# Attention scores as 64-row products in the two halves of the array, with one copy of K

## What was changed

Score products of both passes contract 64 rows: the even head uses rows 0 to 63 of the array, the odd head rows 64 to 127, through `tile_position`. K is kept once, with ones in rows 48 and 49 of each half, so one eviction replaces two. In the second pass the order of products inside a unit alternates between even and odd heads. The first pass has 12 units in place of 11, since the last one, which held all four heads, is split by parity. The causal mask was one bf16 product of 128 rows for each unit; it becomes two fp32r products of 64 rows, the second of which covers only the right half of the diagonal block.

```diff
--- before.py
+++ after.py
@@ -69,6 +69,7 @@
     FC = F // P
     SLOTS = NT + E - 1
     NG = 4
+    HALF = P // 2
     SCALE = float(HD) ** -0.5
     assert (D, HD, S, TB, KC, E, F) == (256, 16, 512, 4, 2, 8, 512)
 
@@ -97,8 +98,7 @@
 
         q_op = [at(f"q_op{b}", [P, 8, S], F32R, (32 + 32 * b) * KB) for b in range(NB)]
 
-        k_op = [[at(f"k_even{b}", [P, 8, S], F32R, (48 + 32 * b) * KB),
-                 at(f"k_odd{b}", [P, 8, S], F32R, (188, 16)[b] * KB)] for b in range(NB)]
+        k_op = [at(f"k_op{b}", [P, 8, S], F32R, (48 + 32 * b) * KB) for b in range(NB)]
         sgu_raw = at("sgu_raw", [P, KC, F2], F32, 32 * KB)
         sgu_lo = at("sgu_lo", [P, KC, F2], F32R, 32 * KB)
         sdn_raw = at("sdn_raw", [P, FC, D], F32, 40 * KB)
@@ -139,6 +139,8 @@
         bv_bc = at("bv_bc", [P, D], F32, 185 * KB)
         rw_sb = at("rw_sb", [P, D], F32, 186 * KB)
         bqk_raw = at("bqk_raw", [P, P], F32, 187 * KB)
+        ident_h = at("ident_h", [P, 2, P], F32R, 196 * KB)
+        mask = at("mask", [P, 2, P], F32R, 197 * KB)
         small = [204 * KB]
 
         def little(name, shape, dt, size):
@@ -150,13 +152,10 @@
             return t
 
         ident = little("ident", [P, P], F32, 4)
-        ident_b = little("ident_b", [P, P], BF16, 2)
-        mask = little("mask", [P, P], BF16, 2)
         mT_hi = little("mT_hi", [16, P], F32R, 4)
         mT_lo = little("mT_lo", [16, P], F32R, 4)
         bqk = little("bqk", [P, 4], F32, 4)
-        k_rows = little("k_rows", [P, 2], F32, 4)
-        k_ones = little("k_ones", [P, 2], F32, 4)
+        k_ones = little("k_ones", [P, 1], F32, 4)
         stats = little("stats", [P, NT, 6], F32, 4)
         mv = little("mv", [P, NT, 2], F32, 4)
         var_e = little("var_e", [P, NT], F32, 4)
@@ -265,7 +264,7 @@
 
 
         LAG = 3
-        M_BANKS = 11
+        M_BANKS = 12
 
         def qk_units(b, mts):
             return [(f"QK{b}{mt}", "AD") for mt in mts]
@@ -275,8 +274,7 @@
 
         def op_units(b, pairs, alone=False):
 
-            return [u for p in pairs for u in ((f"SQ{b}{p}", "D" if p % 2 and not alone else "A"),
-                                               (f"SK{b}{p}", "A" if alone else "AD"))]
+            return [u for p in pairs for u in ((f"SQ{b}{p}", "A"), (f"SK{b}{p}", "A" if alone else "D"))]
 
         x_units = [[(f"X{b}{kc}", "AD") for kc in range(KC)] for b in range(NB)]
         first_units = [(f"W{i}", "AD") for i in range(3)] + [("WO", "AD"), ("RW", "AD")]
@@ -335,15 +333,15 @@
         def m_plan():
 
             return [([0], 3), ([1], 3), ([2], 3), ([3], 3), ([0], 2), ([1], 2), ([2], 2), ([3], 2),
-                    ([0, 2], 1), ([1, 3], 1), ([0, 2, 1, 3], 0)]
+                    ([0, 2], 1), ([1, 3], 1), ([0, 2], 0), ([1, 3], 0)]
 
         def st_plan(u):
 
             if u < 2:
                 return [(2 * u + i, 0, i, 0) for i in range(2)]
             if u < 4:
-                return [(2 * (u - 2) + i, kt, i, c) for i in range(2) for kt, c in ((3, 0), (1, P))]
-            return [(2 * i + k, 2, i, 256 * k) for i in range(2) for k in range(2)]
+                return [(2 * (u - 2) + i, kt, i, c) for kt, c in ((3, 0), (1, P)) for i in range(2)]
+            return [(2 * k + i, 2, i, 256 * k) for k in range(2) for i in range(2)]
 
         def pt_place(j, kt):
 
@@ -410,9 +408,9 @@
                     sp.wait_ge(st_filled, 5 * NG)
                     sp.dma_start(sgu_raw[:, :, :], shared_gate_up.rearrange("(k p) n -> p k n", p=P)).then_inc(shared_loaded, 16)
                     sp.dma_start(sdn_raw[:, :, :], shared_down.rearrange("(k p) n -> p k n", p=P)).then_inc(shared_loaded, 16)
-                    load_wgu((E - 1,))
                     sp.dma_start(bo_bc[:, :], row_broadcast(bout, 0, D)).then_inc(bo_loaded, 16)
 
+            load_wgu((E - 1,))
             sp.wait_ge(st_filled, 5 * GROUPS)
             wdn_v = wdn_sb[:, :].rearrange("p (e k n) -> p e k n", e=E, k=FC)
             for e in range(E):
@@ -476,9 +474,8 @@
             pool.iota(left_sb, [[-P, NT]], base=NT * P, channel_multiplier=-1,
                       allow_small_or_imprecise_dtypes=True).then_inc(consts_ready, 1)
             step(pool.memset(sel[:, :, :, :].bitcast(F32), 0.0))
-            step(pool.memset(mask[:, :], 0.0))
-            step(pool.memset(ident_b[:, :], 0.0))
-            step(pool.memset(k_rows[:, :], 1.0))
+            step(pool.memset(mask[:, :, :].bitcast(F32), 0.0))
+            step(pool.memset(ident_h[:, :, :].bitcast(F32), 0.0))
             step(pool.memset(v_sb[:, :, :, 16:32], 1.0))
             pool.wait_ge(pool_step, steps)
 
@@ -487,19 +484,18 @@
                 view = sel_v[:, m, :, 16 * part:16 * part + 16]
                 step(pool.affine_select(out=view, in_=view.bitcast(F32), compare_op=ALU.not_equal, fill=1.0,
                                         base=0, pattern=[[-16, 8], [-1, 16]], channel_multiplier=1))
-            step(pool.affine_select(out=ident_b[:, :], in_=ident_b[:, :], compare_op=ALU.not_equal, fill=1.0,
-                                    base=0, pattern=[[-1, P]], channel_multiplier=1))
-            step(pool.affine_select(out=mask[:, :], in_=mask[:, :], compare_op=ALU.is_ge, fill=NEG,
-                                    base=0, pattern=[[-1, P]], channel_multiplier=1))
-            step(pool.affine_select(out=k_rows[:, 0:1], in_=k_rows[:, 0:1], compare_op=ALU.is_ge, fill=0.0,
-                                    base=63, pattern=[[0, 1]], channel_multiplier=-1))
-            step(pool.affine_select(out=k_rows[:, 1:2], in_=k_rows[:, 1:2], compare_op=ALU.is_ge, fill=0.0,
-                                    base=-64, pattern=[[0, 1]], channel_multiplier=1))
-
-            for r in (48, 49):
+            for r in range(2):
+                rows = slice(HALF * r, HALF * r + HALF)
+                pool.wait_ge(pool_step, steps)
+                step(pool.affine_select(out=ident_h[rows, :, :], in_=ident_h[rows, :, :].bitcast(F32), compare_op=ALU.not_equal,
+                                        fill=1.0, base=0, pattern=[[HALF, 2], [-1, P]], channel_multiplier=1))
+                step(pool.affine_select(out=mask[rows, :, :], in_=mask[rows, :, :].bitcast(F32), compare_op=ALU.is_ge,
+                                        fill=NEG, base=0, pattern=[[HALF, 2], [-1, P]], channel_multiplier=1))
+
+            for r in (48, 49, HALF + 48, HALF + 49):
                 pool.wait_ge(pool_step, steps)
                 step(pool.affine_select(out=k_ones[:, :], in_=k_ones[:, :], compare_op=ALU.not_equal, fill=1.0,
-                                        base=-r, pattern=[[-64, 2]], channel_multiplier=1))
+                                        base=-r, pattern=[[0, 1]], channel_multiplier=1))
             pool.wait_ge(pool_step, steps)
             pool.memset(rmax[:, :, :], 0.0).then_inc(consts_ready, 1)
             rstd_of(slice(TB, 2 * TB))
@@ -598,11 +594,8 @@
                     prep_unit(name, qk_hi[:, i, :], bank, bias=bqk[:, i:i + 1])
                 if kind == "SQ" and prep.who[name] == "A":
                     prep_unit(name, q_op[b][:, i, :], bank)
-                if kind == "SK":
-                    act.wait_ge(prep_filled, prep.filled(name))
-                    if prep.who[name] == "A":
-                        act.activation(k_op[b][1][:, i, :], bank, ACT.Identity, bias=k_ones[:, 1:2], scale=k_rows[:, 1:2])
-                    prep_unit(name, k_op[b][0][:, i, :], bank, bias=k_ones[:, 0:1], scale=k_rows[:, 0:1])
+                if kind == "SK" and prep.who[name] == "A":
+                    prep_unit(name, k_op[b][:, i, :], bank, bias=k_ones[:, 0:1])
 
             for name, _ in first_units[5:]:
                 if name == "SQ00":
@@ -848,13 +841,9 @@
                                                 bank[:, D * n:D * n + D].rearrange("p (h d) -> p h d", d=HD),
                                                 bv_bc[:, :].rearrange("p (h d) -> p h d", d=HD), ALU.add)
                     ins.then_inc(prep_dve, 1)
-                if kind == "SQ" and prep.who[name] == "D":
+                if kind == "SK" and prep.who[name] == "D":
                     dve.wait_ge(prep_filled, prep.filled(name))
-                    dve.tensor_copy(q_op[b][:, i, :], bank).then_inc(prep_dve, 1)
-                if kind == "SK" and "D" in prep.who[name]:
-                    dve.wait_ge(prep_act, prep.emptied(name, "A"))
-                    dve.tensor_scalar(k_op[b][1][:, i, :], bank, k_rows[:, 1:2], k_ones[:, 1:2],
-                                      ALU.mult, ALU.add).then_inc(prep_dve, 1)
+                    dve.tensor_scalar(k_op[b][:, i, :], bank, k_ones[:, 0:1], None, ALU.add).then_inc(prep_dve, 1)
 
             for name, _ in first_units[5:]:
                 if name == "SQ00":
@@ -1272,12 +1261,17 @@
                     if n >= 2:
                         pe.wait_ge(m_reduced, n - 1)
                     w = P * (qt + 1)
```

(19 more changed lines are left out.)

## The program it belongs to

```python
qkv = jnp.einsum('bsh,oh->bso', x, Wqkv) + bqkv
scores = jnp.einsum('bhqd,bhkd->bhqk', q, k) * scale
scores = jnp.where(causal, -jnp.inf, scores)
attn = jax.nn.softmax(scores, axis=-1)
out = jnp.einsum('bhqk,bhkd->bhqd', attn, v)
```

## Where the time went without the edit

| what | value |
| --- | --- |
| time, median of three | 302.22 us |
| span of the profiled execution | 301.9 us |
| TensorE matmul busy | 256.9 us (85%), 1545 matmuls |
| VectorE busy | 205.8 us (68%) |
| ScalarE busy | 159.8 us (53%) |
| GpSimd busy | 105.3 us (35%) |
| chain that ended last | PE 54%, DVE 18%, POOL 9%, DMA 6% |
| 100 to 120 us | PE busy 20.00, DVE 13.76, ACT 11.04, POOL 4.92 us |
| 40 to 60 us | PE busy 19.01, DVE 13.62, ACT 16.70 us |

### One profiled run, no edit

How to read it: one execution, slowest core, us unless ns; L and a number is a source line. 1 busy time by engine, 2 the same in 40 slices (tenths; PEclk the granted TensorE clock), 3 DMA queues, 4 the chain that set the end, 5 groups by cost and what they waited for, 6 DMA issues and landing times.

```text
span 301.9 us, 4628 instructions
## 1 busy us (share of the span) xinstructions
PE 256.9 (85%) x1545; PEld 196.1 (65%) x1545; DVE 205.8 (68%) x421; ACT 159.8 (53%) x236; POOL 105.3 (35%) x157
## 2 busy tenths in 40 slices
PE   0669899987999999998889799945879999999940
PEld 0559667654665665674678697844758888888830
DVE  2885766786666775568657828633649999999840
ACT  1313488877565565778461554461645757475400
POOL 1920000001322232335411100724626767676762
PEclk9959999999999999999799989995999999999996
DMA  7899991000744728000196300456213323232100
GB/s 244 185 83 134 134 259 44 4 3 1 257 143 167 279 48 323 3 2 0 12 350 198 115 25 2 171 108 211 103 53 92 109 70 117 66 104 70 53 25 0
DMA packets 20095, 32.97 MB, mean 109 GB/s; under 512 B 1880, under 2 KB 12904, under 8 KB 20072
## 3 DMA queue, kind: packets, MB, share of 16 engines
q1 hardware_dynamic: 17104, 27.28, 34.2%
q0 software_dynamic: 1744, 4.20, 4.5%
q10 hardware_dynamic: 1224, 1.19, 1.2%
HBM read 22.43 MB, written 11.02 MB: 111 GB/s over the span
## 4 chain that ended last, share of the span: by engine, by line
PE 54%; DVE 18%; POOL 9%; DMA 6%; issue 6%; ACT 5%; DVEq 0%; ACTq 0%; POOLq 0%
PE ps L1176 45%; PE ps L1318 5%; POOL rstd L473 4%; POOL xs_dram L547 2%; DVE row_sb L802 2%; DMA xs_dram<-row_sb,pos_u 2%; DVE wsl_lo L1143 2%; DMA row_sb<-L_attn_x 2%; DMA ysh_dram<-ysh_sb,pos_u 1%; DVE stats L792 1%; PE ps L1328 1%; DVE h_sb L1106 1%; PE ps L1345 1%; POOL out L565 1%; ACT pT L619 1%
## 5 line engine op out<-in xcount | busy, mean ns | idle before, releaser
L876 DVE TENSOR_REDUCE rmax<-ps 128x1 f32<-128x512 f32 (+3 forms) x88 | 54.1, 638 | 20.5 <-PE ps L1176 18.5
L519 POOL TENSOR_SCALAR_AFFINE_SELECT pT<-pT 128x512 f32<-128x512 f32 (+1 forms) x40 | 22.0, 552 | 104.5 <-ACT pT L619 104.5
L619 ACT ACTIVATE pT<-ps 128x1024 f32<-128x1024 f32 x40 | 40.7, 1026 | 26.5 <-PE ps L1176 26.5
L1143 DVE TENSOR_TENSOR wsl_lo<-wgu_sb,wsl_hi 128x1024 fp32r<-128x1024 f32 x30 | 37.9, 1270 | 2.6 <-ACT wsl_hi L742 2.6
L473 POOL TENSOR_TENSOR rstd<-var_e,mhalf 128x1 f32<-128x1 f32 (+1 forms) x21 | 26.7, 1271 | 34.6 <-DVE var_e L798 26.6
L646 ACT ACTIVATE silu_sb<-ps 128x512 f32<-128x512 f32 x23 | 13.7, 597 | 43.3 <-PE ps L1176 43.3
L1176 PE MATMUL ps<-wsl_hi,xinT_hi 128*128 128x512 f32 x60 | 28.0, 467 | 4.1 <-DVE xinT_lo L1136 3.2
L742 ACT ACTIVATE wsl_hi<-wgu_sb 128x1024 fp32r x30 | 30.3, 1065 | 1.5 <-issue 1.5
L1176 PE MATMUL ps<-wdn_sb,rhT 128*128 x120 | 28.4, 380 | 0.9 <-ACT rhT L646 0.9
L1176 PEld LDWEIGHTS ps<-wdn_sb,rhT 128*128 128x128 f32 x120 | 22.6, 189 | 4.7 <-issue 1.2
L1318 PE MATMUL ps<-pT,v_sb 128*32 128x512 f32 (+3 forms) x256 | 22.0, 441 | 2.7 <-POOL pT L519 2.3
(11 more groups left out here) (174 smaller groups left out, 610.7 us busy)
## 6 DMA issues: line engine op xcount, KB each, us to landing
wgu_sb<-L_ffn_w_gate_up SPq DMA_DIRECT2D x8, 1024.0 KB, 6.1
wdn_sb<-L_ffn_w_down SPq DMA_DIRECT2D x8, 512.0 KB, 7.7
xs_dram<-zero_sb SPq DMA_DIRECT2D x1, 3847.5 KB, 33.8
xin<-xs_dram SPq DMA_DIRECT2D x15, 256.5 KB, 2.8
ysh_dram<-zero_sb SPq DMA_DIRECT2D x1, 1920.0 KB, 38.2
ysh_in<-ysh_dram SPq DMA_DIRECT2D x15, 128.0 KB, 2.2
row_sb<-L_attn_x SPq DMA_DIRECT2D x2, 512.0 KB, 6.4
sgu_raw<-L_ffn_shared_gate_up SPq DMA_DIRECT2D x1, 1024.0 KB, 5.0
```

Source lines behind the costliest of these rows:

```text
L519: pool.affine_select(out=view, in_=view, compare_op=ALU.is_ge, fill=0.0, base=0, pattern=pattern, channel_multiplier=-1).then_inc(causal_d ...
L619: act.activation(pT[:, u, :], st_ps[n % 2].rearrange("p i c -> p (i c)"), ACT.Exp, scale=SCALE) \
L876: dve.tensor_reduce(rmax[:, g % 2, c:c + 4 * (len(heads) - 1) + 1:4], m_ps[n % 2][:, 0:w * len(heads)].rearrange("p (h c) -> p h c", c=w), ...
L1143: dve.tensor_tensor(wsl_lo[s % 2][:, :, cols], owned_half(e, half), wsl_hi[s % 2][:, :, cols].bitcast(F32), ALU.subtract).then_inc(wsl_lo_ ...
```

## A guess before measuring

TensorE was taken to bound the attention stage, with VectorE limiting the gain; 8 us from steady groups, 4 us from lead-in and last groups and 0.82 us from the K copy made 13 us off 302: 289 us, range 280 to 299.

## Measured

The edit cost 8.3% of the run time.

The changed kernel takes 331.02 us (median of four runs, 328.02 to 333.58) against 302.63 us (302.17 to 303.99): the ratio is 1.083, 95% interval 1.0773 to 1.0887. It is slower by 8.3%; the forecast was 289 us. Two of its runs, at 333.6 us, had the TensorE clock lower for longer than the other two, and the ratio rests on the other two, 328.0 and 328.5 us.

What follows compares the result with a forecast made beforehand.

Steps and rivals of the forecast that it cites:

- an even and an odd head's scores overlap: Attention groups: even and odd heads use different array halves, pairs overlap, loads included; scores fall from 5.4 towards 2.7 us.
- 7.4 us of score and mask work in a group becomes 5.0 us at best: TensorE, per group: overlapped scores towards 2.7 us, 24 masks about 2.3 us if the halves overlap.
- 1.6 us of it is saved: Five steady groups: 1.6 of the 2.4 us gain counted in each, 8 us in all.
- the old masks at 0.19 us each: Group of the kernel before: a bf16 mask holds TensorE for 0.19 us, so masks are about 2 us.
- this hand-over: VectorE's row maxima, 6.8 us a group: with two maximum banks each longer fill delays the next reduction, limiting the gain.
- the lead-in and last groups save 0.7 us each: Six lead-in and last groups: 0.7 us saved in each, 4 us in all.
- The second K copy: Before the first scores: this copy leaves the chain of waits, saving 0.82 us.
- The strongest way to the other side: Eight groups: halves run one after another, 13 more masks add 2.5 us each, about 320 us; slower by over 1%: 0.09.

## Review

### Why the prediction was wrong

**The outcome.** The change made the kernel 8.3% slower. The largest part is TensorE's clock: in the steady attention groups it fell to half level in three stretches, 30.7 us in all, where the kernel before has full clock. With every second-pass score product computed twice in these groups, the clock stayed full and the kernel took 317.2 us, against 328 us without the extra work. So the lower clock costs 11 us at least, since the added products can only have cost time of their own.

**The account.** The profiled spans are 301.9 us before and 326.3 us after, 24.4 us apart. The lead-in (three groups whose first-pass scores stand between the products that build Q and K) took 8.15 us of it: the first exponential came at 79.47 us for 71.32 us. The five steady groups behind it took 68.3 us for 51.4 us, 16.8 us more. The same stretch takes 57.2 us with the second pass doubled and the clock full. So some 11 us of the 16.8 are the clock's and at most 5.8 us are longer groups at full clock (11.87 us for 10.63 us). About 0.5 us a group of this is the twelfth unit: with it alone in the kernel before, groups took 11.15 us and the kernel 309.4 us for 303.5. The last three groups took as long as before, 26.1 us for 26.3 us, and 0.3 us came back behind the attention.

**That an even and an odd head's scores overlap: right.** The forecast had them side by side in the two halves of the array, loads included. In the chains of waits, where no first-pass product lies between (in the last groups), two 512-column second-pass products take 0.45 us after the change, for 0.68 before:

```profile
158.45 0.45 PE ps L1299 x2
```

```profile
133.63 0.68 PE ps L1176 x2
```

**That 7.4 us of score and mask work in a group becomes 5.0 us at best, and 1.6 us of it is saved: wrong, the step that failed in the steady part at full clock.** TensorE's busy time in a group went from 10.63 to 10.48 us only, and the group became longer. The forecast priced the old masks at 0.19 us each, about 2 us a group. Without them the kernel before had groups of 9.90 us, so they were 0.72 us. Where a full-width product with its weights loaded follows, it starts 0.04 us after a bf16 mask; in the lead-in, behind the pair of fp32r masks, the next one starts after 0.23 us. So the new masks weighed more against the old ones than the forecast had it. They are still not the main cause: with no mask product at all, the old form takes 296.9 us and the changed one 316.4 us, so 19.6 us of the difference stay. Last, the 12 us group has 1.5 us of idle time in it. In its chain, short scores and reductions alternate, each waiting for the other; over the whole kernel, VectorE's waits for TensorE before the maxima went from 20.5 to 44.5 us, in part because of the lower clock. The forecast named this hand-over, with two maximum banks, as a brake on the gain; it was more than the gain.

**That the lead-in and last groups save 0.7 us each: wrong, in the lead-in in sign.** It lost 8.15 us in three groups. There, one 64-row unit stands between 128-row products, and at each change of shape the next weights aren't loaded under the product that is still streaming. With the units set in even-odd pairs, the first exponential came at 71.54 us, so nearly all of it (7.9 us) came back. The split of these 7.9 us between changes saved and units overlapped was not measured. The second K copy did leave the chain, as the forecast said: the copies ahead of the first scores ended at 31.86 us for 32.43 us, 0.6 us of the 0.8 us counted.

**The clock: no term of the forecast, and the largest part of the loss.** The sum was made as if the steady groups kept the full clock that they had before. What was left out is that the clock can change when the form of the work does. It fell in every kernel run here with 64-row products in its attention, be they scores or masks, other than the one with doubled products. It stayed full through the steady groups of the kernels whose scores and masks had 128 rows. Taking the masks away didn't raise it: the changed kernel then had 0.53 from 120 to 140 us, while the kernel before without masks kept 1.00 in its steady groups.

**The strongest way to the other side,** halves running one after another with about 320 us, named a mechanism that didn't happen; that its time was nearer is luck.

What stays open is why 64-row products let the clock fall. Idle time of this size is not enough by itself: in the lead-in of the kernel before with twelve units, all 128 rows high, TensorE was busy for only 6.84 us of 10, with one wait of 1.78 us, and the clock stayed at 1.00; the changed kernel's first fall came behind 8.32 busy of 9.71 us. Where TensorE idles for longer, the clock of the kernel before falls as well: after its steady groups, from 142 to 146 us, TensorE was busy for 1.84 us, and the clock was 0.50 from 146 to 148 us. What doubling the products restored, the activity or the timing, was not taken apart.

### What to carry to other kernels

Before you pack two half-height products side by side, look at what releases the engine between them (here two buffers and one reducer, which left no gain at full clock). Where they stand among full-height products, set even and odd halves in pairs, so that few changes between 64 and 128 rows are left (7.9 us here), and look at the clock again afterwards: with the pairs it fell earlier, and the end of the attention did not move. When a change takes work off TensorE and the time gets worse, read the granted clock stretch by stretch before anything else; one product form that appears with two durations (1.00 and 1.86 us) is its mark. Price a product by the start of the one behind it, and first make sure that the one behind it was not waiting for something else; the surest price is a run without the product (0.72 us for eleven masks, where rows read one by one had given 2 us).

### What the runs showed of the hardware that was not expected

- More work made the kernel faster: 80 added products in the steady groups took it from 328 to 317 us, with the granted clock at 1.00 where it had been 0.50 for 30.7 us.
- Some idle time did not bring the clock down by itself: with 128-row products it stayed at 1.00 through 10 us in which TensorE was busy for 6.84 us; with 64-row products it fell behind 8.32 busy of 9.71 us.
- At half level the same 16 products took 1.86 us for 1.00 us, while the profile counts TensorE as busy for 10.24 of 10.24 us.
- Behind a bf16 mask of 128 columns the next fp32r product started 0.04 us after it in the lead-in; behind two fp32r mask products of 64 rows it started after 0.23 us, and 0.33 us where the product ahead of them had 128 rows.
- Two even-odd units side by side took about as long as one: their masks start at 61.38 us after scores at 61.05 us, 0.33 us, as in a single unit (68.06 to 68.39 us).
